# Inverting the 16 by 16 blocks of a delta-rule kernel as two 8 by 8 halves and a corner

## What was changed

The 16 by 16 block is inverted as its two 8 by 8 diagonal blocks at once, column by column with a further axis of length 2, up to column 7 (`invert_halves`). The corner is then the inverse of one half times the block's corner times the inverse of the other half, each as a product of 512 elements with both operands broadcast and a sum over groups of eight (`join_halves`). The transposed copy follows as before. The pieces between the chunks are columns 1 to 4, columns 5 to 7, and the two joins; the last two stand together in the last chunk, and the piece that stood behind that chunk's `recur` is gone. The tiles `nblk`, `ublk` have 16 more columns, `prod` has 512 in place of 256.

```diff
@@ -39,7 +39,8 @@
 
 PRO_NORM, PRO_ABS, PRO_G, PRO_DVE = 2, 12, 14, 19
 PRO_POOL, PRO_ACT = 3 + 3 + 5 + E + 7 + 1, 5
-CONV_STEPS, BASE_STEPS, RR_STEPS, K_STEPS = 2 * 8, 2 * BLK - 4, 2, 2
+HALF = BLK // 2
+CONV_STEPS, BASE_STEPS, RR_STEPS, K_STEPS = 2 * 8, 2 * HALF - 3 + 3, 2, 2
 
 MASKED = -1e30
 EP_NORMS, EP_XN2, EP_EXP, EP_COMB = (2, 7, 37), 9, 15, 35
...
@@ -154,10 +155,14 @@
         gz = sb("gz", [P, M, D])
         dec2 = sb("dec2", [P, 2, M, P])
         nmat = sb("nmat", [P, M, P])
-        nblk = sb("nblk", [P, BLK, BLK])
-        ublk = sb("ublk", [P, BLK, BLK])
+        nblk2 = sb("nblk", [P, BLK * BLK + 16])
+        ublk2 = sb("ublk", [P, BLK * BLK + 16])
         tblk = sb("tblk", [P, BLK, BLK])
-        prod = sb("prod", [P, BLK * BLK])
+        prod = sb("prod", [P, HALF * HALF * HALF])
+        nblk, ublk = (t[:, 0:BLK * BLK].rearrange("p (j i) -> p j i", j=BLK) for t in (nblk2, ublk2))
+        ndiag, udiag = (t[:].rearrange("p (b x) -> p b x", b=2)[:, :, 0:BLK * HALF]
+                        .rearrange("p b (j i) -> p b j i", j=HALF)[:, :, :, 0:HALF] for t in (nblk2, ublk2))
+        corner = sb("corner", [P, HALF, HALF])
         U0 = sb("U0", [P, M, 32])
         T0 = sb("T0", [P, M, 64])
         U1 = sb("U1", [P, M, 64])
...
@@ -1200,7 +1205,7 @@
                                                        ALU.mult, ALU.mult)
                         t.then_inc(s["nmat_done"] if which else drained_a[g], 1)
 
-            def invert_blocks(h, lo=1, hi=BLK):
+            def invert_halves(h, lo, hi):
 
                 ds = Steps(d, s["base_step"], h * BASE_STEPS + (2 * lo - 3 if lo > 1 else 0))
                 if lo == 1:
...
@@ -1209,24 +1214,35 @@
                     ds.wait()
                 for i in range(lo, hi):
                     if i == 1:
-                        ds.did(d.tensor_copy(ublk[:, 0:1, 1], nblk[:, 0:1, 1]))
+                        ds.did(d.tensor_copy(udiag[:, :, 0:1, 1], ndiag[:, :, 0:1, 1]))
                         ds.wait()
                         continue
-                    pv = prod[:, 0:i * i].rearrange("p (c j) -> p c j", c=i)
-                    ds.did(d.tensor_tensor(pv, ublk[:, 0:i, 0:i],
-                                           nblk[:, 0:i, i].unsqueeze(1).to_broadcast([P, i, i]), ALU.mult))
+                    pv = prod[:, 0:2 * i * i].rearrange("p (b c j) -> p b c j", b=2, c=i)
+                    ds.did(d.tensor_tensor(pv, udiag[:, :, 0:i, 0:i],
+                                           ndiag[:, :, 0:i, i].unsqueeze(2).to_broadcast([P, 2, i, i]), ALU.mult))
                     ds.wait()
-                    t = d.tensor_reduce(ublk[:, 0:i, i], pv, AX.X, ALU.add)
-                    if i < BLK - 1:
-                        ds.did(t)
-                        if i < hi - 1:
-                            ds.wait()
-                    else:
-                        t.then_inc(s["base_done"], 1)
-                if hi == BLK:
-                    assert 2 * lo - 3 + ds.k == BASE_STEPS or lo == 1, ds.k
-                    d.wait_ge(s["base_done"], h * 2 + 1)
-                    d.tensor_copy(tblk[:].rearrange("p i c -> p c i"), ublk[:]).then_inc(s["base_done"], 1)
+                    ds.did(d.tensor_reduce(udiag[:, :, 0:i, i], pv, AX.X, ALU.add))
+                    if i < hi - 1:
+                        ds.wait()
+                assert hi < HALF or 2 * lo - 3 + ds.k == 2 * HALF - 3 or lo == 1, ds.k
+
+            def join_halves(h, part):
+
+                ds = Steps(d, s["base_step"], h * BASE_STEPS + 2 * HALF - 3 + 2 * part)
+                ds.wait()
+                pv = prod[:].rearrange("p (c i j) -> p c i j", c=HALF, i=HALF)
+                left = corner[:] if part else ublk[:, 0:HALF, 0:HALF]
+                right = ublk[:, HALF:BLK, HALF:BLK] if part else nblk[:, 0:HALF, HALF:BLK]
+                ds.did(d.tensor_tensor(pv, left.unsqueeze(2).to_broadcast([P, HALF, HALF, HALF]),
+                                       right.rearrange("p j i -> p i j").unsqueeze(1)
+                                       .to_broadcast([P, HALF, HALF, HALF]), ALU.mult))
+                ds.wait()
+                if part == 0:
+                    ds.did(d.tensor_reduce(corner[:], pv, AX.X, ALU.add))
+                    return
+                d.tensor_reduce(ublk[:, 0:HALF, HALF:BLK], pv, AX.X, ALU.add).then_inc(s["base_done"], 1)
+                d.wait_ge(s["base_done"], h * 2 + 1)
+                d.tensor_copy(tblk[:].rearrange("p i c -> p c i"), ublk).then_inc(s["base_done"], 1)
 
             def merge_u32(n):
 
...
@@ -1346,15 +1362,14 @@
                     square_sum(h, 3)
                     key_scale(h)
                     decayed(h)
-                invert = [lambda lo=lo, hi=hi: invert_blocks(h, lo, hi)
-                          for lo, hi in ((1, 6), (6, 9), (9, 11), (11, 13), (13, BLK))] if more else [lambda: None] * 5
+                invert = [lambda: invert_halves(h, 1, 5), lambda: invert_halves(h, 5, HALF), lambda: join_halves(h, 0),
+                          lambda: join_halves(h, 1)] if more else [lambda: None] * 4
                 recur(n, 0, ())
                 recur(n, 1, (invert[0],))
                 out_sum(n, 0)
                 recur(n, 2, (invert[1],))
                 out_sum(n, 1)
                 recur(n, 3, [lambda: out_sum(n, 2)] + invert[2:4])
-                invert[4]()
                 out_sum(n, 3)
                 accumulate(n, 0)
                 if most:
...
@@ -1380,7 +1395,9 @@
             conv(0, 4)
             conv(0, 5)
             conv(0, 6)
-            invert_blocks(0)
+            invert_halves(0, 1, HALF)
+            join_halves(0, 0)
+            join_halves(0, 1)
             conv(0, 7)
             for j in range(4):
                 conv(1, j)
```

More of the change, by code:

```diff
@@ L298, in blocks_out @@
                 sp.wait_ge(s["raw_stored"], (h + 1) * 16 * NB)
-                sp.dma_start(nblk[:], raw_blocks.rearrange("k m j i -> (k m) j i")).then_inc(s["raw_loaded"], 16)
+                sp.dma_start(nblk, raw_blocks.rearrange("k m j i -> (k m) j i")).then_inc(s["raw_loaded"], 16)
             def blocks_back(h):
@@ L304, in blocks_back @@
                 sp.dma_start(inv_blocks[1].rearrange("k m c i -> (k m) c i"), tblk[:]).then_inc(s["inv_stored"], 16)
-                sp.dma_start(inv_blocks[0].rearrange("k m c i -> (k m) c i"), ublk[:]).then_inc(s["inv_stored"], 16)
+                sp.dma_start(inv_blocks[0].rearrange("k m c i -> (k m) c i"), ublk).then_inc(s["inv_stored"], 16)
                 sp.wait_ge(s["inv_stored"], (h + 1) * 32)
@@ L417, in _ @@
                 st_.did(po.memset(t[:], 0.0))
-            st_.did(po.memset(ublk[:], 0.0))
+            st_.did(po.memset(ublk2[:], 0.0))
             st_.did(po.memset(acc[:], 0.0))
@@ L422, in _ @@
             st_.wait()
-            st_.did(po.memset(ublk[:].rearrange("p a b -> p (a b)")[:, 0:BLK * BLK:BLK + 1], 1.0))
+            st_.did(po.memset(ublk2[:, 0:BLK * BLK:BLK + 1], 1.0))
             assert st_.k == PRO_POOL, st_.k
```

## The computation

```python
# a gated delta-rule attention layer (32 value heads, 16 key heads, 2 x 512 tokens), then a small mixture of experts
M = -jnp.tril(jnp.einsum('bhnik,bhnjk->bhnij', k_beta, k) * decay, k=-1)
T = solve_triangular(eye - M, jnp.broadcast_to(eye, M.shape), lower=True)
v_new = jnp.einsum('bhnij,bhnjd->bhnid', T, v_beta)
k_cumdecay = jnp.einsum('bhnij,bhnjd->bhnid', T, k_beta * jnp.exp(g)[..., None])
...
xs = tuple((jnp.moveaxis(x, 2, 0) for x in (q, k, v_new, k_cumdecay, g, decay)))
_, outs = jax.lax.scan(step, state0, xs)
```

## The kernel as it stood

| | us |
|---|---|
| three runs, median (lowest to highest) | 1306.37 (1302.29 to 1308.71) |
| profiled execution, its own time | 1305.05 |
| its span | 1303.3 |
| TensorE matmul busy | 1181.9 (91%) |
| VectorE busy | 991.5 (76%) |
| ScalarE busy | 707.9 (54%) |
| GpSimd busy | 388.0 (30%) |
| L1216, products of the inversion, x224 | 85.5 |
| shortest L1216 (4 elements) / product of 144 elements in head 0 | 0.162 / 0.40 each |
| L1219, its sums, x224: shortest / median / longest | 0.158 / 0.231 / 0.391 each |
| L1229, transposed copy of the inverse, x16, median | 0.384 each |
| first copy of L1212 / first copy of L1229 (head 0) start at | 63.0 / 71.9 |
| one round, 560.0 to 626.5: TensorE / VectorE busy | 63.94 / 56.03 |

### Profiler output for the unedited kernel

One profiled execution on the slowest core, in us unless ns is written; L12 is line 12 of the kernel. 1 busy time (PEld: TensorE's weight loads), 2 busy tenths in 40 slices (PEclk: granted clock), 3 DMA queues, 4 the chain that ended last, 5 costly groups with the idle time before them and its releaser, 6 DMA issues.

```text
span 1303.3 us, 26213 instructions
## 1 busy us (share of the span) xinstructions
PE 1181.9 (91%) x9720; PEld 901.1 (69%) x9720; DVE 991.5 (76%) x2385; ACT 707.9 (54%) x1632; POOL 388.0 (30%) x424
## 2 busy tenths in 40 slices
PE   6759999999999999999999999999999997939994
PEld 4438686777777777777677868686868686825553
DVE  4868888888888979797978787979787875464446
ACT  1655757575666667566666666666566653411110
POOL 2412333333333242424233333233333222320000
PEclk9879999999999999999999999999999998878998
DMA  1330211212020303030303030303030103100100
GB/s 56 93 73 18 43 48 27 64 17 70 18 73 17 73 17 73 16 74 18 74 13 79 9 82 9 82 9 83 9 81 10 33 10 84 31 1 13 37 25 33
DMA packets 173293, 55.30 MB, mean 42 GB/s; under 512 B 108304, under 2 KB 173072, under 8 KB 173168
## 3 DMA queue, kind: packets, MB, share of 16 engines
q1 hardware_dynamic: 173168, 53.62, 17.6%
HBM read 46.11 MB, written 7.47 MB: 41 GB/s over the span
## 4 chain that ended last, share of the span: by engine, by line
PE 54%; DVE 30%; ACT 11%; issue 2%; POOL 1%; SPq 1%; DMA 0%; POOLq 0%; DVEq 0%; ACTq 0%
DVE yv L1161 10%; PE bank L620 9%; PE bank L609 6%; PE bank L838 5%; PE bank L667 5%; PE bank L653 5%; DVE prod L1216 5%; PE bank L683 4%; PE bank L697 3%; PE bank L706 3%; PE bank L592 3%; DVE ublk L1219 3%; ACT v L916 3%; PE bank L595 3%; ACT yqk L890 2%; PE bank L731 2%
## 5 line engine op out<-in xcount | busy, mean ns | idle before, releaser
L468 POOL TENSOR_TENSOR Xm<-Xm,gz 128x512 f32<-128x512 f32 x64 | 82.8, 1294 | 295.1 <-DVE Xm L1296 194.8
L1161 DVE SCALAR_TENSOR_TENSOR yv<-bank,convT,yv 128x511 f32<-128x511 f32 (+2 forms) x192 | 140.2, 744 | 32.7 <-ACT yv L884 28.1
L436 POOL TENSOR_TENSOR dec<-dec,below 128x1024 f32<-128x1024 f32 x32 | 75.0, 2363 | 282.4 <-DMA dec<-decay_rows 282.4
L1161 DVE SCALAR_TENSOR_TENSOR yqk<-bank,convT,yqk 128x511 f32<-128x511 f32 (+2 forms) x192 | 141.8, 747 | 6.5 <-ACT yqk L884 2.0
L731 PE MATMUL bank<-Wo,xT 128*128 128x256 f32 x512 | 123.6, 384 | 23.3 <-ACT xT L980 12.9
L609 PE MATMUL bank<-xnT,Wqk 128*128 128x512 f32 x256 | 124.1, 611 | 8.7 <-DVE yv L1161 8.7
L609 PE MATMUL bank<-xnT,Wv 128*128 128x512 f32 x256 | 124.2, 620 | 2.4 <-DVE attn L1197 2.4
L731 PEld LDWEIGHTS bank<-Wo,xT 128*128 128x128 f32 x512 | 92.3, 190 | 48.2 <-DVE acc L1329 22.2
L620 PE MATMUL bank<-Wz,xnT 128*128 128x256 f32 x512 | 121.3, 380 | 0.0
L620 PEld LDWEIGHTS bank<-Wz,xnT 128*128 128x128 f32 x512 | 95.2, 191 | 11.6
L1269 DVE SCALAR_TENSOR_TENSOR w_<-bank,scal,v 128x128 f32<-128x128 f32 x192 | 54.1, 345 | 64.5 <-PE bank L667 64.5
(11 more groups left out here) (178 smaller groups left out, 2464.2 us busy)
## 6 DMA issues: line engine op xcount, KB each, us to landing
dec<-decay_rows SPq DMA_DIRECT2D x32, 512.0 KB, 6.3
Wqk<-L_attn_W_qkvz_dram SPq DMA_DIRECT2D x16, 256.0 KB, 7.5
Wv<-L_attn_W_qkvz_dram SPq DMA_DIRECT2D x16, 256.0 KB, 2.8
Wz<-L_attn_W_qkvz_dram SPq DMA_DIRECT2D x16, 256.0 KB, 3.1
Wo<-L_attn_W_out_dram SPq DMA_DIRECT2D x16, 256.0 KB, 3.3
raw_blocks<-nmat SPq DMA_DIRECT2D x128, 16.0 KB, 1.7
nblk<-raw_blocks SPq DMA_DIRECT2D x16, 128.0 KB, 2.0
inv_blocks<-tblk SPq DMA_DIRECT2D x16, 128.0 KB, 1.7
```

Source lines behind the costliest of these rows:

```text
L436: po.tensor_tensor(rows, rows, below[:].unsqueeze(1).to_broadcast([P, M // 2, P]), ALU.add).then_inc(s["masked"], 1)
L468: po.tensor_tensor(by_chunk(core, c), by_chunk(core, c), by_chunk(gz, c), ALU.mult).then_inc(s["x_gated"], 1)
L1161: t = d.scalar_tensor_tensor(y_[:, back:], ring_a[j % 4][:, 0:S - back], tap_of(TAPS - 1 - back, h, j), y_[:, back:], ALU.mult, ALU.add)
```

## Measured

Run time went down by 0.82%.

The changed kernel takes 1293.99 us (median of 6 runs, 1292.34 to 1297.53); the kernel before took 1303.24 us (6 runs, 1301.91 to 1308.71). The ratio is 0.9918, with a 95% interval of 0.99 to 0.9936. Run again later on the chip of the other experiments, the changed kernel took 1293.15 us beside 1304.49 us, ratio 0.9905 (0.9887 to 0.9924). So it is about 0.9% faster, 9 to 11 us, where 1310 us had been forecast.

A forecast was written before the change was run, and what follows sets the result against it. The prediction took TensorE, busy 91% of the span, to bound the kernel. A loss of 0.4 us in each of 15 rounds, +6 us, less about 2 us for head 0's inversion, gave 1310 us, range 1298 to 1320.

The forecast's parts named there:

- The loop: Each of 15 rounds was to take 0.4 us longer, +6 us in all.
- What bounds the kernel, and where: TensorE, busy 91% of the span; near the change it loses 0.56 us before its third output product, awaiting the first accumulation.
- The prices of the new instructions: On VectorE, a 512-element product 1.05 us, a reduction of 512 0.68 us; an inversion falls from about 9.3 to 7.1 us.
- The failed step: In the last chunk, the second join product meets GpSimd's 1.04 us multiply, adding about 0.6 us before the core addition.
- The loss ahead of the second output product: TensorE's second output product waits for the bank the core addition frees at 614.0: about 0.9 us lost.
- The accumulation's end: The first accumulation ends at 617.7, as before; the 0.56 us wait closes only because TensorE is already late.
- Head 0's inversion: Ahead of the loop, where the chain runs through this inversion: about 2 us saved.
- a way to the other side: Faster joins end the addition before TensorE wants the bank: 1296 us; faster by over 0.5% was given 0.16.

## Afterwards

### Why the prediction was wrong

The main cause of the measured gain: in each round of the loop TensorE had waited 0.56 us until VectorE, busy with the rest of the inversion, had accumulated an output and so freed a PSUM bank. The new form takes VectorE past that point 0.64 us earlier in the round, and the wait is gone: 10.3 us over the kernel before, 1.3 us after. A round in which TensorE's clock never falls takes 66.03 us in place of 66.51. The loop gave 5.8 us from round 0 to 14, the inversion of head 0 ahead of the loop 2.1 us, and the end of the kernel, from round 14 on, 1.3 us. With 1.85 us of useless sums put in behind the core addition (the first work of VectorE behind the joins), which fit into its new idle time of 2.1 us, the kernel took 1293.1 us, like the changed kernel beside it (1293.2 us). With 3.04 us of them it took 1314.1 us, slower than before the change: the wait came back, 0.33 us a round, and of the 19 us lost in the loop about 8 go with the longer round and about 11 with a clock of TensorE that was lower for longer (54.6 us in place of 30.7).

The forecast of 1310 us was 1306.4, plus 6 for the loop, minus 2 for head 0. The kernel before took 1303.2 us in the six runs beside the changed one, where 1306.4 had been the median of three: that is 3 of the 16 us. The loop is the term that was wrong, by 12 us and in its sign.

Point by point:

- **What bounds the kernel, and where.** The forecast named TensorE and that wait. This was right.
- **The prices of the new instructions.** A product of 512 elements was put at 1.05 us, its sum at 0.68, one inversion at 7.1 us in place of 9.3. Measured: 1.02 to 1.06 (1.55 once, in the last round, where GpSimd's multiply had begun first), 0.69, and 7.2 in place of 9.3. The product costs about 2 ns an element, where the accumulation, also of 512 elements and two operands (one of them in PSUM), took 0.68 us. In the product one operand is read with 64 bytes from element to element. The Trainium skill's page "SBUF — State Buffer", section "Door 1: The DMA port swizzle", says that accesses which cross to a new 16-byte line pay a penalty, so that four float32 are as far as one can stride for free. This trace agrees in its direction; no run here varied the stride.
- **The failed step: that the second join product would stand still under GpSimd's multiply, for about 0.6 us.** It had been read from a product of the old inversion (144 elements, 0.84 us in place of 0.40), where GpSimd had begun 0.46 us earlier. Here, in one round, the product began at 603.35 and GpSimd's multiply at 603.83: the product took 1.03 us, and GpSimd's multiply 1.46 in place of 1.04. So the core addition came 0.7 us sooner than forecast. With the second join moved behind the core addition the order was the other way round, and the product took 1.78 us. In these rounds the operation that began first kept its length (1.03 and 1.04 us) and the later one waited. The Trainium skill, "GPSIMD Engine Reference", section "8. Key points", has GpSimd share its SBUF interfaces with VectorE, with contention where a VectorE instruction has two SBUF inputs. The traces agree, since sums, with one input, kept 0.69 us beside GpSimd's multiply.
- **The loss ahead of the second output product, forecast at 0.9 us a round.** It was 0.32 us. (0.9 less the 0.56 us wait is 0.34 us, or 5 us in 15 rounds, where the forecast had 0.4 and 6.) The bank was free 0.05 us before it was wanted; what came last was the transposition ahead of the product, which waited for GpSimd's multiply, 0.42 us longer than before and begun 0.77 us later, as a four-element product ahead of it took 0.96 us in place of 0.20 beside the first join's product. Without that the bank would have cost nearly as much. With the second join moved behind the addition these 0.3 us came back (such a round took 65.68 us, the kernel 1289.6 us); the run removes both causes and does not part them.
- **The accumulation's end.** Forecast at the same time as before (617.7 on the time scale of the old round), measured 617.0. This is the same 0.7 us, carried on through gate, square and sum. So instead of 0.4 us lost in a round, 0.4 to 0.5 us were won: from the merge of round 0 to that of round 14 the kernel is 5.8 us shorter, where 6 us longer had been forecast over 15 rounds.
- **Head 0's inversion.** Forecast 2 us, measured 2.1 us.
- **What the sum left out.** The last rounds have less TensorE work, so VectorE shows more: the wait for the accumulation in round 14 fell from 2.49 to 1.28 us, and the wait for the inverted blocks from DRAM in round 15 from 3.2 to 0.8 us. Together that is 3.6 us, of which the end of the kernel gave 2.3 us back.

The forecast also named a way to the other side, at 1296 us: join products at about 1.04 ns an element that escape GpSimd, an addition that comes before TensorE wants its bank, and no 0.56 us wait. Its time is near the measured one, and part of it came true: the second product escaped and the wait went. But the products took 2 ns an element, and the core addition still came 0.76 us later in the round than before, which with GpSimd's delay left the 0.32 us. That its time fits is in part luck: it left out the last rounds and these 0.32 us, and started 3 us too high.

### What to carry to other kernels

VectorE work next to a bound TensorE has a price that jumps: three spare sums a round (28 us of VectorE time over the kernel) cost nothing that could be measured and five cost 20 us. So find the engine's idle time in the stretch, count only what goes beyond it, and look at TensorE's clock, which here more than doubled the loss. To move work behind the instruction that TensorE waits for doesn't help when TensorE waits for the next ones as well: with the last piece of the old inversion moved behind the sum and the accumulation, VectorE stood idle for 2.1 us in its place and did it 3.4 us later, one wait of 0.56 us became others of 1.4 and 1.5 us, and the kernel went from 1303 to 1341 us. And when two engines contend for the same operands' memory, ask who begins first before putting the stall down to one of them.

### What the runs showed of the hardware

- A short wait of TensorE can cost more than its length. Behind a wait of 0.70 us for a convolution (in the changed kernel also a second one of 0.44 us) the granted clock fell in some rounds to the lower of its two levels, 1.2 GHz, and came back 3.4 us later; each such stretch cost about 1.7 us of full clock (in some rounds of the kernel with the last piece of the old inversion moved, 3.4 us). It came at the same place of the round, yet in other rounds from one execution of the same program to the next: between 106 and 1066 us six stretches before, seven after, five with the second join moved, thirteen with five spare sums. Why one round has it and the next doesn't, with the same rows, stays open.
- The stretches multiplied small changes. With the last piece of the old inversion moved behind the accumulation, TensorE's waits in the loop grew from 35.5 us (15.6 and 12.1 and 7.8) to 48.2 us (21.5 and 20.0 and 6.7), and the loss by the clock, between 106 and 1066 us, from 10.2 to 30.7 us.
- Between VectorE's products of two SBUF operands and GpSimd's multiplies the later one waited, on either side and alike in every round: 1.03 us became 1.78 on VectorE, 1.04 became 1.46, 1.27 became 2.07 and a product of four elements 0.20 became 0.96 us on GpSimd.
